# Two graph layers with residuals and normalizations: the second dense layer's result kept as two float16 tiles, its gain and shift applied by float16 products

## The diff under test

The second layer's result is no longer saved as float32. ScalarE saves the high half as float16, scaled, and VectorE then writes what is left as a low float16 half, from the same banks. Diagonals of the gain are made as a high and a low float16 tile, and each block of the result is scaled by three float16 products of 128 columns instead of one of float32. The shift is added in the first two banks as the product of a constant tile with two diagonals, repeated along the columns; those diagonals are also brought into two rows, which ScalarE copies out of PSUM, and the other banks take the shift from these rows. The residual's identity carries the same scale (G_SCALE). VectorE computes the low half of the last pair after the diagonals.

```diff
@@ -41,6 +41,7 @@
 L_SCALE = 2.0 ** 10
 C_SCALE = 2.0 ** 8
 W_SCALE = 2.0 ** 8
+G_SCALE = 2.0 ** 4
 
 
 def resnorm_kernel(nc, x, adj, alpha, w, d, fc_w, fc_b, W1, b1, g1, be1, W2, b2, g2, be2, out):
@@ -103,7 +104,6 @@
     PLACES = NB // 2
     assert (SETUP + PER) % NB == 0
     assert PAIRS == 2 * PLACES
-    PARTS = 3
     Z_SCALE = W_SCALE * X_SCALE
 
     ctx = ExitStack()
@@ -138,12 +138,12 @@
         ident16 = sb("ident16", [P, P], F16)
         ones = sb("ones", [P, P])
         sums16 = sb("sums16", [P, T, 2 * K3], F16)
-        adiag = sb("adiag", [P, P])
-        shift_col = sb("shift_col", [P, PARTS - 1])
-        shift_parts = sb("shift_parts", [P, PARTS + 1], BF16)
-        shift_rows = sb("shift_rows", [P, N], BF16)
-        ones_bf = sb("ones_bf", [P, P], BF16)
-        ident_bf = sb("ident_bf", [P, P], BF16)
+        gain_diag = sb("gain_diag", [P, 2, P], F16)
+        shift_diag = sb("shift_diag", [P, 2, P], F16)
+        shift_rows = sb("shift_rows", [P, N], F16)
+        scaled_ident = sb("scaled_ident", [P, P], F16)
+        scaled_ones = sb("scaled_ones", [P, P], F16)
+        pick = sb("pick", [P, 2, 2], F16)
         half = sb("half", [P, 2 * T])
         scratch = sb("scratch", [P, 16])
         stats = sb("stats", [P, T, 2 * T, 6])
@@ -198,6 +198,8 @@
         bias_cols = setup_view(COEFS * 2)
         d_col = setup_view(2)
 
+
+        o_split = z_all[:, 0, :].bitcast(F16).rearrange("p (c h n) -> p c h n", c=PAIRS, h=2)
 
         y_full = s01[:, :, :, :].rearrange("p k t c -> p (k t c)").rearrange("p (q h n) -> p q h n", q=2, h=HT)
 
@@ -248,6 +250,7 @@
         bn_rstd = sem("bn_rstd")
         affine_ready = sem("affine_ready")
         y_full_ready = sem("y_full_ready")
+        o_hi = sem("o_hi")
         o_saved = sem("o_saved")
         fin_stats = sem("fin_stats")
         fin_mv = sem("fin_mv")
@@ -258,7 +261,7 @@
         last_pair_ready = sem("last_pair_ready")
         x1_saved = sem("x1_saved")
         gain_ready = sem("gain_ready")
-        parts_ready = sem("parts_ready")
+        shift_ready = sem("shift_ready")
         parts_in_rows = sem("parts_in_rows")
         rows_ready = sem("rows_ready")
         stored = [sem(f"stored{q}") for q in range(PLACES)]
@@ -331,7 +334,6 @@
             pool.memset(sums16[:], 0.0).then_inc(consts_ready, 1)
             pool.wait_ge(consts_ready, 5)
             pool.memset(sums16[:, :, 2:3], 1.0).then_inc(consts_ready, 1)
-            pool.memset(ones_bf[:], 1.0)
 
             for t in range(T):
                 pool.wait_ge(l_hi, t + 1)
@@ -505,9 +507,9 @@
 
                 act.wait_ge(bank_read, k * 4 + (U_OUT + 2 * q + 2))
                 carry_act(3 + q)
-                act.activation(z_all[:, 0, bass.ds((k * 2 + q) * (2 * N), 2 * N)],
+                act.activation(o_split[:, bass.ds(k * 2 + q, 1), 0, :].rearrange("p c n -> p (c n)"),
                                banks[:, HALF + 2 * q:HALF + 2 * q + 2, :].rearrange("p b n -> p (b n)"),
-                               ACT.Copy).then_inc(o_saved, 1)
+                               ACT.Copy, scale=X_SCALE / Z_SCALE).then_inc(o_hi, 1)
 
             act.wait_ge(act_read, ACT_SETUP + G * ACT_PER)
             act.wait_ge(affine_ready, 1)
@@ -523,6 +525,9 @@
             for q in range(2):
                 save_out(PAIRS // 2 - 1, q)
 
+            act.wait_ge(parts_in_rows, 1)
+            act.activation(shift_rows[0:2, :], banks[0:2, NB - 3, :], ACT.Copy).then_inc(rows_ready, 1)
+
 
             def last_layernorm(k, q, first):
                 if not first:
@@ -564,7 +569,11 @@
             for j in range(EULER_STEPS):
                 dve.tensor_scalar(forced[:, j, 0:D], ident[:], DT if j else DT + 1.0, None, ALU.mult)
             dve.memset(forced[:, :, D:CW], 0.0)
-            dve.tensor_copy(ident_bf[:], ident[:])
+            dve.tensor_scalar(scaled_ident[:], ident[:], G_SCALE, None, ALU.mult)
+            dve.memset(scaled_ones[:], G_SCALE)
+            step(dve.memset(pick[:], 0.0))
+            for h in range(2):
+                dve.memset(pick[:, h, h:h + 1], 1.0)
             dve.tensor_copy(ident16[:], ident[:]).then_inc(ident16_ready, 1)
 
 
@@ -713,7 +722,7 @@
 
             dve.wait_ge(bn_loaded, 16 * 6)
             for n, (gain, shift) in enumerate(((bn_in[:, 1, :], bn_in[:, 2, :]), (bn_in2[:, 1:2], bn_in2[:, 2:3]))):
-                for k, (v, scale) in enumerate(((gain, X_SCALE / Z_SCALE), (gain, X_SCALE), (shift, X_SCALE))):
+                for k, (v, scale) in enumerate(((gain, (X_SCALE / Z_SCALE, G_SCALE)[n]), (gain, X_SCALE), (shift, X_SCALE))):
                     last = dve.tensor_scalar(bn_const[:, n, k, 0:v.shape[1]], v, scale, None, ALU.mult)
             step(last)
 
@@ -821,19 +830,40 @@
                 dve.wait_ge(bn_rstd, bn)
                 dve.tensor_tensor(c[4], gain_z, c[1], ALU.mult)
                 step(dve.tensor_tensor(c[5], c[3], c[1], ALU.mult))
-                dve.tensor_tensor(c[5], c[5], shift, ALU.add).then_inc(affine_ready, 1)
-
+                if bn == 2:
+                    dve.tensor_scalar(gain_diag[:, 0, :], ident[:], c[4], None, ALU.mult)
+                step(dve.tensor_tensor(c[5], c[5], shift, ALU.add))
 
             dve.wait_ge(bank_read, U_OUT)
             for h in range(HT):
                 last = dve.bn_aggr(bnmv[:, h, :], stats1[:, h].rearrange("p b s -> p (b s)"))
             step(last)
             affine(1, HT, bnmv[:, :, 0], bnmv[:, :, 1], bn_in[:, 0, :])
-
-            with dve.Fori(0, G) as g:
-                for b in range(GB):
+            carry_dve(5)
+            dve.memset(scratch[:, 6:7], 0.0).then_inc(affine_ready, 1)
+
+            def out_low(g, q):
+
+                dve.wait_ge(o_hi, g * 2 + (q + 1))
+                carry_dve(GB + q)
+                at = bass.ds(g * 2 + q, 1)
+                dve.scalar_tensor_tensor(o_split[:, at, 1, :].rearrange("p c n -> p (c n)"),
+                                         banks[:, HALF + 2 * q:HALF + 2 * q + 2, :].rearrange("p b n -> p (b n)"),
+                                         X_SCALE / Z_SCALE, o_split[:, at, 0, :].rearrange("p c n -> p (c n)"),
+                                         ALU.mult, ALU.subtract).then_inc(o_saved, 1)
+
+            def out_stats(g, q):
+                for b in (2 * q, 2 * q + 1):
                     dve.wait_ge(matmuls_done, g * GB + (U_OUT + b + 1))
                     dve.bn_stats(stats2[:, g * GB + b, :], banks[:, HALF + b, :]).then_inc(bank_read, 1)
+
+            with dve.Fori(0, G - 1) as g:
+                for q in range(2):
+                    out_stats(g, q)
+                    out_low(g, q)
+            out_stats(G - 1, 0)
+            out_low(G - 1, 0)
+            out_stats(G - 1, 1)
 
 
             dve.wait_ge(bank_read, U_FIN)
@@ -842,20 +872,12 @@
 
 
             gain2, shift2 = bnw[:, 4, 0:1], bnw[:, 5, 0:1]
-            dve.wait_ge(affine_ready, 2)
-            dve.tensor_scalar(adiag[:], ident[:], gain2, None, ALU.mult).then_inc(gain_ready, 1)
-            left = shift2
-            for n in range(PARTS):
-                ins = dve.tensor_copy(shift_parts[:, n:n + 1], left)
-                if n == PARTS - 1:
-                    ins.then_inc(parts_ready, 1)
-                else:
-                    step(ins)
-                    less = shift_col[:, n:n + 1]
-                    step(dve.tensor_tensor(less, left, shift_parts[:, n:n + 1], ALU.subtract))
-                    left = less
-            dve.wait_ge(parts_in_rows, 1)
-            dve.tensor_copy(shift_rows[0:PARTS, :], banks[0:PARTS, NB - 1, :]).then_inc(rows_ready, 1)
+            dve.scalar_tensor_tensor(gain_diag[:, 1, :], ident[:], gain2, gain_diag[:, 0, :], ALU.mult,
+                                     ALU.subtract).then_inc(gain_ready, 1)
+            step(dve.tensor_scalar(shift_diag[:, 0, :], ident[:], shift2, None, ALU.mult))
+            dve.scalar_tensor_tensor(shift_diag[:, 1, :], ident[:], shift2, shift_diag[:, 0, :], ALU.mult,
+                                     ALU.subtract).then_inc(shift_ready, 1)
+            out_low(G - 1, 1)
 
 
             with dve.Fori(0, PAIRS // PLACES) as k:
@@ -875,7 +897,7 @@
 
                     dve.wait_ge(fin_mv, done)
                     dve.tensor_scalar(neg_mean[:, q, a:e], mv[:, q, a:e, 0], -1.0, None, ALU.mult)
-                    dve.tensor_scalar(var[:, q, a:e], mv[:, q, a:e, 1], EPS * X_SCALE ** 2, None,
+                    dve.tensor_scalar(var[:, q, a:e], mv[:, q, a:e, 1], EPS * (G_SCALE * X_SCALE) ** 2, None,
                                       ALU.add).then_inc(fin_var, 1)
 
             q = PLACES - 1
@@ -1087,7 +1109,7 @@
 
             def residual(n, g, t):
                 for h in range(2):
-                    pe.matmul(banks[:, n, :], ident16[:], x1_all[:, g, h, t, :], start=(h == 0), stop=False)
+                    pe.matmul(banks[:, n, :], scaled_ident[:], x1_all[:, g, h, t, :], start=(h == 0), stop=False)
 
 
```

(52 more changed lines are left out.)

## What the kernel has to compute

```python
def _layernorm(x, axis=-1, eps=1e-05):
    m = jnp.mean(x, axis=axis, keepdims=True)
    v = jnp.var(x, axis=axis, keepdims=True)
    return (x - m) / jnp.sqrt(v + eps)

# x: (16, 512, 128), adj: (512, 512)
x = _layernorm(x + L0(x, adj, ...), axis=-1)      # 8 Euler steps with adj, w_eff and fc_in
...
# L1: a graph layer and two dense layers, each followed by a batch normalization over all 16 * 512 rows
agg = jnp.einsum('nm,bmd->bnd', A_hat, features)
x = agg.reshape(-1, d)                            # (8192, 128)
h = jax.nn.relu(_batchnorm(x @ W1.T + b1, g1, be1))   # (8192, 256)
out = h @ W2.T + b2                               # (8192, 128)
out = _batchnorm(out, g2, be2)
...
x = _layernorm(x + L1(x, adj, ...), axis=-1)
```

## Baseline

| | us |
|---|---|
| time before, median of 3 runs (447.83 to 448.12) | 448.08 |
| span of the profiled execution | 446.2 |
| TensorE (PE) busy | 425.9 |
| VectorE (DVE) busy | 253.2 |
| ScalarE (ACT) busy | 177.1 |
| GpSimd (POOL) busy | 61.8 |

### Profiler output for the unedited kernel

One profiled execution on the slowest core, in us unless ns is written; L12 is line 12 of the kernel. 1 busy time (PEld: TensorE's weight loads), 2 busy tenths in 40 slices (PEclk: granted clock), 3 DMA queues, 4 the chain that ended last, 5 costly groups with the idle time before them and its releaser, 6 DMA issues.

```text
span 446.2 us, 6197 instructions
## 1 busy us (share of the span) xinstructions
PE 425.9 (95%) x2082; PEld 215.6 (48%) x2082; DVE 253.2 (57%) x791; ACT 177.1 (40%) x335; POOL 61.8 (14%) x86
## 2 busy tenths in 40 slices
PE   3899999999999999999999999999999999999992
PEld 3555445654444465444446644444564444333771
DVE  4979923546692345486425547562455648335875
ACT  3622321111782211258320124842111276995494
POOL 1300000000710000052000003400000160000453
PEclk9999699999999999999999999999999999999997
DMA  8000400001162000033500003070000001000056
GB/s 220 4 2 3 92 0 1 1 0 50 45 125 65 0 0 0 0 94 98 90 0 0 0 0 94 28 161 0 0 0 0 0 19 76 1 0 0 19 174 186
DMA packets 37293, 18.39 MB, mean 41 GB/s; under 512 B 19232, under 2 KB 36256, under 8 KB 36768
## 3 DMA queue, kind: packets, MB, share of 16 engines
q1 hardware_dynamic: 35552, 17.70, 15.7%
q10 hardware_dynamic: 1728, 0.53, 0.5%
HBM read 5.64 MB, written 4.19 MB: 22 GB/s over the span
## 4 chain that ended last, share of the span: by engine, by line
PE 76%; issue 10%; DVE 8%; ACT 2%; DMA 1%; POOL 1%; ACTq 0%; DVEq 0%; POOLq 0%
PE banks L899 22%; PE banks L901 22%; PE banks L900 22%; PE banks L1133 4%; DMA z_all<-in_L_gnn_d 1%; DVE stats L784 1%; PE banks L1065 1%; PE banks L1137 1%; ACT s L464 1%; PE banks L1090 1%; DVE stats L807 1%; DVE feats L736 1%; DVE s L780 1%; PE banks L1009 1%; ACT x_nodes L409 1%
## 5 line engine op out<-in xcount | busy, mean ns | idle before, releaser
L348 POOL TENSOR_TENSOR rstd<-var,half 128x4 f32<-128x4 f32 (+1 forms) x26 | 30.0, 1154 | 297.9 <-DVE var L794 284.6
L736 DVE SCALAR_TENSOR_TENSOR feats<-banks,feats 128x512 f16<-128x512 f32 x48 | 32.2, 687 | 64.6 <-ACT feats L444 64.6
L899 PE MATMUL banks<-coef,feats 128*128 128x384 f16 x192 | 62.6, 326 | 0.0
L900 PE MATMUL banks<-coef,feats 128*128 128x384 f16 x192 | 62.6, 326 | 0.0
L901 PE MATMUL banks<-coef,feats 128*128 128x384 f16 x192 | 62.6, 326 | 0.0
L444 ACT ACTIVATE feats<-banks 128x512 f16<-128x512 f32 x48 | 28.7, 597 | 65.7 <-PE banks L901 65.1
L759 DVE SCALAR_TENSOR_TENSOR s<-banks,bias 128x256 f32<-128x256 f32 x64 | 27.2, 424 | 43.8 <-PE banks L901 43.3
L899 PE MATMUL banks<-m_pow,x_nodes 128*128 128x512 f16 x128 | 49.8, 389 | 0.0
L900 PE MATMUL banks<-m_pow,x_nodes 128*128 128x512 f16 x128 | 49.6, 388 | 0.0
L901 PE MATMUL banks<-m_pow,x_nodes 128*128 128x512 f16 x128 | 49.5, 387 | 0.0
L453 ACT ACTIVATE s_x<-s 128x512 f16<-128x512 f32 x16 | 10.1, 630 | 86.3 <-DVE s L763 86.3
(11 more groups left out here) (177 smaller groups left out, 701.9 us busy)
## 6 DMA issues: line engine op xcount, KB each, us to landing
s<-in_x SPq DMA_DIRECT2D x16, 256.0 KB, 3.8
x_all<-s_x SPq DMA_DIRECT2D x4, 1024.0 KB, 5.3
out<-feats SPq DMA_DIRECT2D x14, 256.0 KB, 2.8
z_all<-in_adj SPq DMA_DIRECT2D x1, 1024.0 KB, 5.7
out<-feats ACTq DMA_DIRECT2D x2, 256.0 KB, 3.1
z_all<-in_L_gnn_W SPq DMA_DIRECT2D x2, 128.0 KB, 5.2
z_all<-in_L_gnn_w SPq DMA_DIRECT2D x1, 64.0 KB, 5.5
z_all<-in_L_gnn_fc_in_w SPq DMA_DIRECT2D x1, 64.0 KB, 5.5
```

Source lines behind the costliest of these rows:

```text
L348: pool.tensor_tensor(rstd[:, q, a:e], var[:, q, a:e], half[:, a:e], ALU.pow).then_inc(rstd_ready, 1)
L736: dve.scalar_tensor_tensor(lo, bank(SETUP + v), scale, hi, ALU.mult, ALU.subtract).then_inc(bank_read, 1)
L899: pe.matmul(dst, sta[0], mov[0], start=first, stop=False)
L900: pe.matmul(dst, sta[0], mov[1], start=False, stop=False)
```

## Forecast, written ahead of the run

The prediction took a loop of statistics, save and low half to bound the second layer, and TensorE's banks, then ScalarE, the last stretch. +1.2 + 0.3 + 0.15 - 2.2 = -0.55 us gave 447.5 us, range 445.6 to 450.2 us.

## Measured

About level: a run takes 0.46% less time than it did.

| | before | after |
|---|---|---|
| time, median of 20 runs each, us | 447.83 | 444.5 |
| ratio, with its 95% interval | | 0.9954 [0.9933, 0.9975] |
| span of the profiled execution, us | 446.2 | 440.7 |
| TensorE busy, us | 425.9 | 419.0 |
| VectorE busy, us | 253.2 | 261.5 |

The kernel became faster by 0.46% (0.25% to 0.67%). The ratio is not the quotient of the two medians, which would be 0.9926. Single times of either kernel lie in about four groups (before: near 444.6, 446.1, 447.9 and 449.2 us; after: near 442.8, 444.3, 446.2 and 447.4 us), so two medians can differ by how often each group came up. Paired in order, the groups lie 1.7 to 1.8 us apart; that they belong together in this order is an assumption.

What follows compares the result with a forecast made beforehand.

Steps and rivals of the forecast that it cites:

- second layer, up to its last statistics: Second layer: statistics, save and low half form a loop of 3.7 to 3.9 us a pair; about +1.2 us over seven pairs.
- one more diagonal ahead of the first scaled product: Between the second layer and the last stretch: one more diagonal before the first product costs some +0.3 us.
- added step of the first batch normalization: The added step of the first affine, counted between the two stretches, costs some +0.15 us.
- final stretch: Final normalization to the end: cheaper scaling on TensorE, not all kept because of ScalarE; counted as -2.2 us.
- 2.5 to 3 us for TensorE: Last stretch: twelve float16 products at 0.8 us gain 0.1 to 0.3 us in each of 16 banks.
- rival for slower: Last stretch: each product with its weight load takes 0.11 us, ten banks add 4.4 us, some 453 us; chance of slower 0.26.
- an earlier start of the last normalization: Last stretch: ScalarE starts no more than 0.5 us sooner, the shift's rows being off the first two banks' path.
- ScalarE at 2.9 us a pair of banks: Last stretch: ScalarE needs 2.9 us for a pair of banks against TensorE's 3.5 us, so not all gain is kept.

## Looking back

### Why the prediction had the direction right and the gain too small

The forecast was 447.5 us, 0.55 us or 0.12% below the 448.08 us before, with 445.6 to 450.2 us as the range. The measured ratio, 0.46% faster, puts those 448.08 us at 446.0 us, inside the range; the median of the 20 runs, 444.5 us, lies below it. In what follows, the gain's diagonal is the end of the vector instruction that releases the first scaled bank, and the tail runs from there to the end of the span. Term by term, against the two profiled executions:

| | forecast, us | traces, us |
|---|---|---|
| second layer, up to its last statistics | +1.2 | +0.51 |
| one more diagonal ahead of the first scaled product | +0.3 | +0.25 |
| added step of the first batch normalization | +0.15 | +0.13 |
| final stretch | -2.2 | -2.61 |
| sum | -0.55 | -1.72 |

**What made it faster.** In the final stretch TensorE fills each bank of PSUM with the residual, the scaled result and the shift, and there TensorE's time for the banks set the end. The scaling took 0.89 us a bank as four float32 products and takes 0.67 us as twelve float16 ones (1.09 and 0.77 us where no residual lies between); a bank of the second round, in which the eight banks are used again, went from 1.75 to 1.52 us. Over the 16 banks of the chains the scaling went from 15.7 to 11.2 us, 4.5 us less. Two costs of the change took 1.6 us of this back: the residuals of eleven banks instead of nine now lie behind the gain's diagonal (2 x 0.54 us), and the shift of the first banks takes 0.54 us more. What is left agrees with the timeline: the last bank's shift starts 437.20 - 411.70 = 25.50 us behind the diagonal before and 431.44 - 408.81 = 22.63 us after, 2.87 us sooner, and the tail became 2.61 us shorter. Against that stand +0.76 us between the second layer's first product and the diagonal, and 0.13 us ahead of that product (TensorE idle for 0.80 instead of 0.67 us). The sum, some -1.7 us, fits the 1.7 to 1.8 us between the groups in which the single times of the two kernels lie; the measured ratio is 0.9954 [0.9933, 0.9975].

**The products were put too dear, and two costs were left out.** The forecast put a float16 product of 128 columns at an estimated 0.07 us, a quarter of what a 512-column product took in the chain, and so the twelve at 0.8 us. They took 0.67 us, 0.056 us each, although each has a weight load of its own. The forecast left out that two more banks' residuals move behind the diagonal (1.08 us) and that the shift's wide products are longer (0.54 us). So its 2.5 to 3 us for TensorE met the measured 2.87 us by luck: a gain put too small and costs put at nothing cancelled. The forecast's rival for slower, 0.11 us for each product because of its load, didn't happen: in the timeline of the changed kernel the starts are 0.05 to 0.06 us apart:

```profile
415.59 0.22 PE L1158 MATMUL banks<-gain_diag,z_all 128*128 128x128 f16 x1
415.65 0.22 PE L1159 MATMUL banks<-gain_diag,z_all 128*128 128x128 f16 x1
415.70 0.22 PE L1160 MATMUL banks<-gain_diag,z_all 128*128 128x128 f16 x1
```

The loads are 0.098 us long in the groups of this stretch, so they overlap with the products and with each other. Four float32 products at 0.89 us come to sixteen times 0.056 us: one float32 product costs as much as four of float16, so three instead of four is the gain of 0.22 us a bank. The Trainium skill has the spacing of back-to-back products as about 56 ns for 128 columns at the full clock ("TensorE: Matmul & The Clock Gate", "Wait — 56ns, not 53.3ns?") and four passes for a true float32 product ("FP8 and Floating Point Precision", "TensorE Precision Notes"); this case's trace agrees with both, by 0.67 / 12 and 0.89 / 16 us.

**The shift was rightly given no gain of its own.** The forecast counted at most 0.5 us from an earlier start of the last normalization and priced the gain by the products. With the first two banks' shift taken from the rows again, the time from the second layer's first product to the end was 65.27 us against 65.33 us; with the shift alone on the kernel before it was 67.08 us against 67.18 us. The new shift alone let VectorE start 1.3 us sooner behind the diagonal (1.69 instead of 2.96 us), and that bought nothing, because TensorE's banks came at TensorE's rate.

**The second layer was right in kind and in its period, too dear in the sum; this is the largest error.** The forecast had statistics, save and low half in one loop of 3.7 to 3.9 us a pair; it ran at 3.78 us. It charged +1.2 us for seven pairs, where 3.78 - 3.69 us a pair comes to 0.6 us, and +0.3 us for the extra diagonal. The trace shows +0.76 us for both together against the profiled execution of before, 0.25 us of it behind the last statistics. The forecast also called VectorE close to the 3.69 us of a pair; it had two statistics of 0.70 us in a pair and sat idle for the rest, and that room is what took up most of the low half's 1.23 us. Without the low half the changed kernel's stretch fell from 33.44 to 32.30 us, so the low half costs 1.14 us there. The kernel before has two rhythms, though: in one profile its second layer ran at 3.69 us a pair and the stretch took 32.68 us, in another (with the new shift alone, the same code in this stretch) at 3.64 us and 32.14 us. Both terms together therefore lie between 0.8 and 1.3 us, and which rhythm is the usual one isn't known; by the second, the sum of the traces is -1.2 us instead of -1.7 us.

**The cap lay lower than the forecast's, and was not ScalarE alone.** The forecast held that a part of TensorE's gain would be lost to ScalarE at 2.9 us a pair of banks. With twelve products TensorE needs 3.05 us a pair and still sets the pace, so nearly all was kept: 2.61 of 2.87 us. The 0.26 us went behind TensorE's last bank, to GpSimd and VectorE. ScalarE has become continuous, as its timeline of the changed kernel shows,

```profile
415.81 19.49 ACT L541 ACTIVATE feats<-banks,shift,rstd 128x128 f32<-128x128 f32 x55 [4.52 <-POOL shift L353]
```

where before it had idle gaps of about 0.6 us between its last pairs. With a third of the products left out, TensorE's 3.5 us gave 0.87 us. TensorE lost 1.2 us to waits for ScalarE to free banks (2.79 us a pair), but the chain that ended last went through VectorE's statistics at 2.54 us a pair, without a wait for TensorE from 415.17 us on. ScalarE and VectorE ended within 0.1 us of each other.

**What stays open.** Why the granted clock fell in the setup of some executions wasn't tried. In the profiled execution of before its means were 0.78 and 0.58 over 6 and 5 us, which by an estimate from them cost 3.4 us, twice the effect of the change. It isn't the whole of the difference between executions: the changed kernel's runs near 444.3 us and five of those near 447.3 us have the same mean granted clock, 0.99. No run has the float16 products without the new shift and the moved residuals; their 4.5 us is read from the chains.

### What to carry to other kernels

Where short float32 products on TensorE set the end, three float16 products of a high and a low half cost three quarters of one float32 product in this case, even at 128 columns with a new weight load each; here the float32 product of the same trace divided by four gave the price of one (0.056 us), and a longer product scaled down gave too much (0.07 us). Then count what making the low half costs on the engine that must make it, which work the change moves behind the wait that starts the stretch, and how far the next engines are behind: here TensorE needed 3.05 us for a pair of banks, ScalarE 2.8 us and VectorE 2.5 us, and a further cut of TensorE's work gave a quarter of itself. When single times fall into groups, measure a change from an event that both traces share to the end.

### What the runs showed of the hardware

The end of the chain passed to other engines. In the changed kernel the last pair of banks depends on GpSimd, which takes its powers in order, the 1.64 us of the pair before ahead of the last pair's own; the chain that ended last goes through it:

```profile
430.50 0.18 DVE var L900
430.68 0.07 issue
430.74 1.64 POOL rstd L350
...
432.46 0.20 POOL shift L353
432.66 0.97 POOL rstd L350
...
433.73 1.36 DVE feats L909 x4
```

VectorE's own work ahead of the last tiles ends at 433.65 us and GpSimd's power at 433.63 us, so VectorE does not sit idle here; the two are level. In the kernel before the chain went from TensorE's last bank through VectorE alone. The granted clock of TensorE also fell in one execution's setup while TensorE's records were busy without a gap (means of 0.78 and 0.58, where another execution had 1.00).
